# Feed-forward matrix: even and odd rows summed apart over 256 columns

## The chip, the cores and the metric

The kernel runs on one core of a Trainium2 chip. The metric is the device time of one launch in microseconds (us). Every run here is of one program on one core. The engines are TensorE (PE: matmuls, with their weight loads as PEld), VectorE (DVE), ScalarE (ACT), GpSimd (POOL) and SyncE (SP), which issues the loads and stores. Each engine executes its own list of instructions in order; they wait for each other by semaphores that only count up.

## The reference

The input x is 8 x 2048 rows of 512 numbers. Each row is layer-normalised, goes through a linear attention (elu + 1 on queries and keys, one key-value matrix per head and batch), a projection, a residual and two layer norms, and is added to x. Then comes the part that the change touches:

```python
w = jax.lax.complex(w_freq_real, w_freq_imag)      # 512 x 512
x_freq = jnp.fft.fft(x, axis=-1)
y_freq = jnp.einsum('bnd,do->bno', x_freq, w)
y = jnp.real(jnp.fft.ifft(y_freq, axis=-1))
return y + bias
```

This is linear in x, so it is one real 512 x 512 matrix M: y = x M + bias. The kernel makes M once, on the chip, from w, and then uses it for all 128 row tiles. The layer norm behind it lets the kernel centre every row of M.

## The kernel before

The 16384 rows are 128 tiles of 128 rows, in 32 groups of four. Step t of the main loop does the first stage (normalise, transpose, queries, keys, key times x sums) of group t and the second stage (attention output, norms, feed-forward) of group t - 4. The lists of each engine are written out by hand, in an order fixed for each engine on its own.

Products that matter for precision are done as three fp32r matmuls of a high and a low half (split_product, L1641 to L1643). The products that make M are plain float32 matmuls; each is shown in the trace as two records, two passes over the moving columns.

M is made in the setup and in step 1 (step_open(0) and step_open(1), L1808), by these functions:

- fold(k), k = 0 to 7 (L1042), on VectorE. wr and wi arrive with their columns in the order 0 to 256, 511 down to 257. Sums and differences of mirrored columns give w_cos and w_sin, 4 x 512 columns each. Folds 0 to 3 use wr, 4 to 7 wi. Two of each four copy one column of each of four blocks.
- dft_product(n), n = 0 to 3 (L1784), on TensorE: w_cos times cos plus w_sin times sin, 128 rows of the result at a time, 8 float32 matmuls of 512 columns into PSUM bank 6.
- left_col(n), left_half(n) (L1080, L1084), on VectorE: subtract the last column from the whole block and put it in s_T.
- m_product(n) (L1795), on TensorE: 4 float32 matmuls of 512 columns, s_T times right_half, again into bank 6.
- m_stats, m_moments, m_centre (L1100 to L1114), on VectorE: centre each row and divide by 512; m_bias (L1116) adds the bias row to the last block. m_high (L597, ScalarE) and m_low (L1122, VectorE) split the result into w_m.

All eight products use bank 6, so each waits until the one before has been read: dft_product(n) for st_ok n, m_product(n) for mc_ok n. Between them stand the first-stage operations of group 1: project_q and project_k (12 matmuls each), outer_kx (12) and transposes (first_stage_turns). The ScalarE work beside them is relu_q, exp_q, relu_k, exp_k, k_high, x1_high, x1t_hi and make_x1f; the VectorE work q_feature, k_feature, k_low, x1t_low, stats_1, moments_1; GpSimd makes the row scales (scales_1) and x1_low. fb_stats, fb_moments and fb_centre (L1088 to L1098) centre the bias.

The constants cos and sin (dft, 2 x 1024 KB) and one more block (dft_mid, 256 KB, held in gamma_bc) are loaded on SP's queue (L217 to L221), then the spread matrix, bd, beta and two blocks of wd. Then SP waits for all folds, loads the bias (fb), does the loads of step 1, waits for the last m_product (L267), loads gamma and goes on with step 2. make_spread and share_bd (L1126, L1130) need spread and bd; in VectorE's list they stand before left_col(0).

Of the kernel before, what the change touches and what calls it, by code (L numbers as in the profile page):

```python
# [5 lines left out]
P = 128  # L6
D = 512
# [45 lines left out]
def build(nc, x, wq, wk, wv, wd, rows, bd, gamma, beta, wr, wi, fbias, dft, dft_mid, consts, spread_f, out):  # L53
    with ExitStack() as ctx:
# [65 lines left out]
        mid, spread_sb = gamma_bc, z_f  # L120
# [20 lines left out]
        def z_bank(u, s):  # L141
# [3 lines left out]
        wr_in, wi_in, cos_in, sin_in, cst_in, wq_in, wk_in, wv_in, mid_in, spread_in, fb_in, bd_in, bc_in = (  # L145
            sem(n) for n in "wr_in wi_in cos_in sin_in cst_in wq_in wk_in wv_in mid_in spread_in fb_in bd_in bc_in".split())
        row_in = sems("row_in", 3)
        folded, wless, wsplit_hi, wsplit_lo, m1_ps, col_ok, st_ok, m2_ps, ms_ok, mm_ok, mc_ok, mb_ok, m_hi_ok, m_lo_ok, fb_ok, misc_ok, setup_pool = (
            sem(n) for n in ("folded wless wsplit_hi wsplit_lo m1_ps col_ok st_ok m2_ps ms_ok mm_ok mc_ok mb_ok m_hi_ok m_lo_ok "
# [27 lines left out]
        def _(sp):  # L177
# [43 lines left out]
            sp.dma_start(mid[:], dft_mid).then_inc(mid_in, 16)  # L221
# [276 lines left out]
        def _(act):  # L498
# [259 lines left out]
            k_high(3)  # L758
            relu_q(4)
            x1_high(4)  # L760
            exp_q(4)
            make_x1f(8)
            relu_q(5)
# [5 lines left out]
            make_x1f(10)  # L769
            relu_q(7)  # L770
# [3 lines left out]
            k_high(4)  # L774
            x1t_hi(8)
            relu_k(5)
            exp_k(5)
            k_high(5)
            m_high(0)
            x1_high(6)  # L780
            x1t_hi(9)
            make_x1f(11)
            relu_k(6)
            exp_k(6)
            k_high(6)
            x1t_hi(10)
            m_high(1)
            x1_high(7)
            relu_k(7)
            exp_k(7)  # L790
            k_high(7)
            x1t_hi(11)
            m_high(2)
            m_high(3)
# [69 lines left out]
        def _(dve):  # L864
# [177 lines left out]
            def fold(k):  # L1042

                w, even, odd = (wr_sb, w_cos, w_sin) if k < 4 else (wi_sb, w_sin, w_cos)
# [986 lines left out]
```

## Time and profile before

| | us |
|---|---|
| three runs | 2195.4, 2199.61, 2199.67 |
| median | 2199.61 |
| the profiled execution | 2198.03 |
| its span (first to last instruction) | 2196.2 |
| TensorE busy in the span | 2097.0 (95%) |
| VectorE | 1617.7 (74%) |
| ScalarE | 982.2 (45%) |
| GpSimd | 969.7 (44%) |

Busy time is the time in which an engine has an instruction under way. Matmuls are pipelined, and their records overlap; what one costs is the distance from one start to the next. The granted clock (PEclk) is the share of full TensorE clock that was granted in a stretch. A float32 matmul counts as two.

### The profile page before, as it was taken

How to read it: one execution, taken by the hardware profiler on the slowest of the kernel's cores; microseconds unless marked ns; L12 is line 12 of the kernel's file. 1: busy time of each engine (PE TensorE's matmuls, PEld its weight loads, DVE VectorE, ACT ScalarE, POOL GpSimd, SP SyncE). 2: the span in 40 equal slices, each digit the busy share in tenths (PEclk: the TensorE clock that was granted, in tenths of full speed). 3: DMA queues.
4: the chain of work that ended last, by engine and by line, in shares of the span. 5: the costliest groups of instructions: out<-in, count | busy, mean ns of one | idle time of the engine just before them, and what ended most of it. 6: DMA issues, size and time to landing. Idle time of an engine off the chain costs nothing.

```text
span 2196.2 us, 28665 instructions
## 1 busy us (share of the span) xinstructions
PE 2097.0 (95%) x9568; PEld 1648.8 (75%) x9568; DVE 1617.7 (74%) x2774; ACT 982.2 (45%) x1751; POOL 969.7 (44%) x1799
## 2 busy tenths in 40 slices
PE   6999999999999999999999999999999999997776
PEld 4677678777778777877787777787777777785555
DVE  5343777778777877778777787778777787766786
ACT  4245454444444444444544444444444444442222
POOL 2112354535445454444545454444544444542444
PEclk9999999999999999999999999999999999998899
DMA  6010111121111111121111111111111211111111
GB/s 219 25 29 29 56 41 58 49 68 59 45 52 58 54 53 58 49 73 43 44 53 58 63 53 58 44 58 54 58 49 58 68 44 53 44 34 44 43 58 43
DMA packets 65184, 120.81 MB, mean 55 GB/s; under 512 B 6928, under 2 KB 7056, under 8 KB 65040
## 3 DMA queue, kind: packets, MB, share of 16 engines
q1 hardware_dynamic: 65040, 118.99, 17.4%
q8 instruction: 78, 1.28, 0.3%
q14 instruction: 66, 0.54, 0.1%
HBM read 85.41 MB, written 33.55 MB: 54 GB/s over the span
## 4 chain that ended last, share of the span: by engine, by line
PE 50%; DVE 26%; POOL 14%; issue 6%; ACT 3%; DMA 0%; ACTq 0%; DVEq 0%; POOLq 0%
PE bank L1641 14%; PE bank L1643 14%; PE bank L1642 14%; POOL q_hl L329 3%; DVE late L992 2%; DVE late L1017 2%; DVE bn L869 2%; DVE late L1039 2%; POOL r L283 2%; DVE k_f L895 2%; DVE x_T L881 2%; DVE bnu L1005 1%; DVE late L963 1%; PE bank L1765 1%; DVE late L999 1%
## 5 line engine op out<-in xcount | busy, mean ns | idle before, releaser
L322 POOL TENSOR_TENSOR x_hl<-x1f,x_hl 128x512 fp32r<-128x512 f32 x128 | 165.7, 1295 | 219.9 <-ACT x_hl L500 219.9
L1641 PE MATMUL bank<-w_m,x_T 128*128 128x512 f32 x512 | 213.3, 417 | 35.8 <-DVE x_T L1033 35.8
L329 POOL TENSOR_TENSOR q_hl<-q_T,q_hl 128x512 fp32r<-128x512 f32 x128 | 165.9, 1296 | 181.7 <-ACT q_hl L500 180.8
L1641 PE MATMUL bank<-kvw,q_hl 128*128 128x512 f32 x512 | 209.5, 409 | 11.8 <-POOL q_hl L329 8.3
L1641 PE MATMUL bank<-x_T,w_qT 128*128 128x512 f32 x512 | 210.8, 412 | 1.9 <-DVE x_T L881 1.4
L1641 PE MATMUL bank<-w_kT,x_T 128*128 128x512 f32 x512 | 208.4, 407 | 1.8 <-DVE q_T L889 1.8
L1643 PE MATMUL bank<-w_m,x_T 128*128 128x512 f32 x512 | 208.4, 407 | 0.0
L1642 PE MATMUL bank<-w_m,x_T 128*128 128x512 f32 x512 | 208.1, 407 | 0.0
L1641 PE MATMUL bank<-k_hl,x_hl 128*128 128x512 f32 x512 | 206.5, 403 | 1.2 <-DVE k_hl L901 1.2
L521 ACT ACTIVATE e_q<-bank 128x512 f32<-128x512 f32 x128 | 76.6, 599 | 290.2 <-PE bank L1643 257.1
L500 ACT ACTIVATE x_T<-bank 128x512 fp32r<-128x512 f32 x256 | 149.8, 585 | 125.2 <-PE bank L1765 113.6
L1642 PE MATMUL bank<-kvw,q_hl 128*128 128x512 f32 x512 | 203.7, 398 | 0.0
L1643 PE MATMUL bank<-kvw,q_hl 128*128 128x512 f32 x512 | 203.6, 398 | 0.0
L1643 PE MATMUL bank<-x_T,w_qT 128*128 128x512 f32 x512 | 201.1, 393 | 0.0
L1642 PE MATMUL bank<-x_T,w_qT 128*128 128x512 f32 x512 | 201.1, 393 | 0.0
L1643 PE MATMUL bank<-w_kT,x_T 128*128 128x512 f32 x512 | 200.9, 392 | 0.0
L1643 PE MATMUL bank<-k_hl,x_hl 128*128 128x512 f32 x512 | 200.4, 391 | 0.0
L1642 PE MATMUL bank<-k_hl,x_hl 128*128 128x512 f32 x512 | 199.5, 390 | 0.0
L1642 PE MATMUL bank<-w_kT,x_T 128*128 128x512 f32 x512 | 199.4, 389 | 0.0
L500 ACT ACTIVATE k_hl<-k_f 128x512 fp32r<-128x512 f32 x128 | 80.8, 632 | 189.1 <-DVE k_f L895 188.8
L992 DVE SCALAR_TENSOR_TENSOR late<-late,rsh,beta_bc 128x512 f32<-128x512 f32 x128 | 96.8, 756 | 88.3 <-POOL rsh L283 88.0
L591 ACT ACTIVATE junk<-bank 128x512 bf16<-128x512 f32 x128 | 75.0, 586 | 183.3 <-PE bank L1643 183.2
(126 smaller groups left out, 5020.6 us busy)
## 6 DMA issues: line engine op xcount, KB each, us to landing
xa<-x_dram SPq DMA_DIRECT2D x128, 256.0 KB, 2.8
late<-x_dram SPq DMA_DIRECT2D x128, 256.0 KB, 2.6
out_dram<-late SPq DMA_DIRECT2D x128, 256.0 KB, 2.2
w_d<-wd_dram SPq DMA_DIRECT2D x32, 256.0 KB, 2.8
q_T<-dft_dram SPq DMA_DIRECT2D x2, 1024.0 KB, 6.8
q_T<-wq_dram SPq DMA_DIRECT2D x1, 1024.0 KB, 8.2
kx_T<-wk_dram SPq DMA_DIRECT2D x1, 1024.0 KB, 5.4
late<-wr_dram SPq DMA_DIRECT2D x1, 1024.0 KB, 8.7
```

The lines of the kernel that those rows point to most:

```text
L283: return pool.tensor_tensor(rs, ve, mhalf[:], ALU.pow).then_inc(rs_done, 1)
L322: pool.tensor_tensor(x1_hl[:, m % 2, 1, :], x1f[:, m % 5, :], x1_hl[:, m % 2, 0, :], ALU.subtract).then_inc(x1lo_ok, 1)
L329: pool.tensor_tensor(q_hl[:, n % 2, 1, :, :], q_T[:, s % 5, :, i * P:(i + 1) * P], q_hl[:, n % 2, 0, :, :], ALU.subtract).then_inc(qlo_ok, 1)
L500: return act.activation(dst, src, ACT.Copy)
L521: act.activation(e_q[:], mm_ps[m % 2][:], ACT.Relu, scale=-1.0).then_inc(rq_ok, 1)
L591: act.activation(junk[:], y_bank(n)[:], ACT.Square, accum_out=ssq[:, n % 2:n % 2 + 1]).then_inc(ysq_ok, 1)
L869: dve.bn_stats(bn1[:, j, :], xa[:, j, :]).then_inc(bn1_ok, 1)
L881: dve.tensor_tensor(x1_T[:, 1, :, i * P:(i + 1) * P], t_ps[:].rearrange("p (c n) -> p c n", c=C), x1_T[:, 0, :, i * P:(i + 1) * P], ALU.su ...
L992: dve.scalar_tensor_tensor(out=h[:, j, :], in0=h[:, j, :], scalar=rsh[:, j:j + 1], in1=beta_bc[:], op0=ALU.mult, op1=ALU.add).then_inc(a_o ...
L1641: pe.matmul(dst, left_hi, right_hi, start=start, stop=False, **kw)
L1642: pe.matmul(dst, left_hi, right_lo, start=False, stop=False, **kw)
L1643: return pe.matmul(dst, left_lo, right_hi, start=False, stop=stop, **kw)
```

## The change

A cosine of an even frequency, and a sine too, has period 256 in its column; of an odd frequency it changes its sign there. So a sum over all frequencies at column n + 256 is the even part minus the odd part at column n. The change sums the even frequencies into columns 0 to 255 of bank 6 and the odd ones into columns 256 to 511, each over 256 columns only, and then adds and subtracts the two. Both the left product and the right one are done so. The host puts rows (even first, then odd) and columns of wr and wi in a matching order and divides the right factor (back, 512 x 256) by 512.

Since an instruction of VectorE now needs both halves, ScalarE first copies the odd half into odd_sb (odd_left, odd_matrix), and VectorE does scalar_tensor_tensor twice: bank minus column plus odd, bank minus column minus odd. The folds become ten. gamma has its own place from the start, and SP's wait for the last product goes. Some VectorE and ScalarE instructions of step 1 change places. The core of the diff, with the host's part and renamed semaphores left out:

```diff
-        cosm, sinm, w_cos, w_sin = q_T[:, 2], q_T[:, 3], q_T[:, 4], kx_T
+        halves = lambda a: a.rearrange("p c (h n) -> p (c h) n", n=D // 2)
+        cosm, sinm, w_cos, w_sin = halves(q_T[:, 2, 0:2]), halves(q_T[:, 2, 2:4]), q_T[:, 4], kx_T
+        backm, odd_sb = halves(q_T[:, 3, 0:2]), halves(q_T[:, 3, 2:3])
...
-            sp.dma_start(mid[:], dft_mid).then_inc(mid_in, 16)
+            sp.dma_start(backm, chunked(back)).then_inc(back_in, 16)
...
-            sp.wait_ge(folded, 8)
+            sp.dma_start(gamma_bc[:], gamma.partition_broadcast(P)).then_inc(bc_in, 16)
+            sp.wait_ge(folded, 10)
             sp.dma_start(fb, fbias.partition_broadcast(P)).then_inc(fb_in, 16)
             step_inner(1)
-            sp.wait_ge(m2_ps, C)
-            sp.dma_start(gamma_bc[:], gamma.partition_broadcast(P)).then_inc(bc_in, 16)
...
+            def odd_left(n):
+                act.wait_ge(m1_ps, n + 1)
+                wait(act, st_ok, n - 1)
+                copy(odd_sb[:, n % 2, :], banks[6][:, half:D]).then_inc(odd1_ok, 1)
+
+            def odd_matrix(n):
+                act.wait_ge(m2_ps, n + 1)
+                if n < 2:
+                    act.wait_ge(st_ok, C - 1 + n)
+                else:
+                    act.wait_ge(mc_ok, n - 1)
+                copy(odd_sb[:, n % 2, :], banks[6][:, half:D]).then_inc(odd2_ok, 1)
...
+                first = k < 5
+                w, plus, minus = (wr_sb, w_cos, w_sin) if first else (wi_sb, w_sin, w_cos)
...
+                if k % 5 == 0:
+                    made = dve.tensor_copy(plus[:, :, 0:2], w[:, :, 0:2])
                 else:
+                    a, b, c = (2, P + 1, 2 * P) if k % 5 < 3 else (2 * P, 3 * P, D)
+                    low, high = w[:, :, a:b], w[:, :, b:c]
...
             def left_col(n):
-                dve.wait_ge(m1_ps, n + 1)
-                dve.tensor_copy(cols[:, n:n + 1], banks[6][:, LAST:D]).then_inc(col_ok, 1)
-
-            def left_half(n):
+                dve.wait_ge(odd1_ok, n + 1)
+                dve.tensor_tensor(cols[:, n:n + 1], banks[6][:, half - 1:half], odd_sb[:, n % 2, half - 1:half],
+                                  ALU.subtract).then_inc(col_ok, 1)
+
+            def left_even(n):
+
                 dve.wait_ge(col_ok, n + 1)
-                dve.tensor_scalar(s_T[:, n, :], banks[6][:], cols[:, n:n + 1], None, ALU.subtract).then_inc(st_ok, 1)
+                dve.scalar_tensor_tensor(out=s_T[:, n, 0:half], in0=banks[6][:, 0:half], scalar=cols[:, n:n + 1],
+                                         in1=odd_sb[:, n % 2, :], op0=ALU.subtract, op1=ALU.add).then_inc(sa_ok, 1)
+
+            def left_odd(n):
+
+                dve.wait_ge(sa_ok, n + 1)
+                dve.scalar_tensor_tensor(out=s_T[:, n, half:D], in0=banks[6][:, 0:half], scalar=cols[:, n:n + 1],
+                                         in1=odd_sb[:, n % 2, :], op0=ALU.subtract, op1=ALU.subtract).then_inc(st_ok, 1)
...
             def dft_product(n):
                 o = slice(n * P, (n + 1) * P)
                 wait(pe, st_ok, n)
...
+                pe.wait_ge(folded, 10)
+                pe.wait_ge(cos_in, 16)
+                pe.wait_ge(sin_in, 16)
+                for h in range(2):
+
+                    for part, (left, right) in enumerate(((w_cos, cosm), (w_sin, sinm))):
+                        for j in (2 * h, 2 * h + 1):
+                            mm = pe.matmul(banks[6][:, h * half:(h + 1) * half], left[:, j, o], right[:, j, :],
+                                           start=(part == 0 and j == 2 * h), stop=(part == 1 and j == 2 * h + 1))
                 mm.then_inc(m1_ps, 1)
 
             def m_product(n):
...
+                for h in range(2):
+                    for j in (2 * h, 2 * h + 1):
+                        mm = pe.matmul(banks[6][:, h * half:(h + 1) * half], s_T[:, j, o], backm[:, j, :],
+                                       start=(j == 2 * h), stop=(j == 2 * h + 1))
                 mm.then_inc(m2_ps, 1)
```

m_stats and m_moments become the statistics of the even half (the odd parts of a row's two halves cancel in its mean), and m_centre becomes m_even and m_odd in the same form as left_even and left_odd. Their order in step 1:

```diff
             k_feature(7)
+            m_stats(2)
             k_low(7)
-            m_stats(2)
             m_moments(2)
-            m_centre(2)
             x1t_low(11)
+            m_even(2)
+            m_odd(2)
             m_low(2)
```

In VectorE's list the wr folds stand as fold(0), moments_1(4), fold(1), fold(2), q_feature(0), fold(3), stats_1(5), fold(4), moments_1(5), and the wi folds, 5 to 9, all behind x1t_low(5); make_spread and share_bd move up behind k_low(2). fb_stats stands between left_even(0) and left_odd(0). In ScalarE's list odd_left(0) follows k_high(3), odd_left(1) make_x1f(8), odd_left(2) make_x1f(10), odd_left(3) k_high(4); odd_matrix(n) follows exp_k(5 + n) for n up to 2, ahead of k_high(5 + n), and odd_matrix(3) stands before m_high(3); x1_high(7) comes before m_high(1).

## Rows read from the trace of the kernel before

**Rows 1.** The page: busy time, share of the span and instructions of each engine.

```profile
PE 2097.0 (95%) x9568; PEld 1648.8 (75%) x9568; DVE 1617.7 (74%) x2774; ACT 982.2 (45%) x1751; POOL 969.7 (44%) x1799
```

**Rows 2.** Windows: stretch, busy us (instructions) of the five engines, PEclk, DMA share, GB/s.

```profile
24.80:29.20 4.40, 4.38 (x10) 3.47 (x11) 2.42 (x2) 1.91 (x1) 0.00 (x0) 1.00 0.65 239
...
60.70:136.80 76.10, 76.10 (x258) 47.02 (x257) 27.27 (x51) 21.73 (x36) 9.12 (x16) 1.00 0.05 15
...
1960.00:2196.20 236.20, 175.75 (x715) 131.40 (x713) 174.21 (x299) 60.55 (x117) 101.58 (x200) 0.89 0.15 46
```

**Rows 3.** Chain of waits: start us, us on the chain, what.

```profile
60.90 6.87 PE bank L1791 x16
...
107.92 3.44 PE bank L1801 x8
...
216.83 3.65 PE bank L1713 x32
```

**Rows 4.** By source line: engine, op, names, count: ns min/median/max, starts, form.

```profile
L1791 PEld LDWEIGHTS bank<-q_T x32: 187/190/190, 60.5 to 100.3; 128*128 128x128 f32 x32
```

**Rows 5.** Timeline of TensorE, around products 0 and 1: start us, us, what.

```profile
67.83 0.40 PE L1642 MATMUL bank<-x_T,w_qT 128*128 128x512 f32 x1
...
70.11 0.39 PE L1643 MATMUL bank<-x_T,w_qT 128*128 128x512 f32 x1
70.34 3.59 PE L1791 MATMUL bank<-q_T 128*128 128x512 f32 x8
```

**Rows 6.** Lines by form: line, engine, op, shapes, count; busy us, mean ns.

```profile
L963 DVE SCALAR_TENSOR_TENSOR late<-late,r,bank 128x512 f32<-128x512 f32 x128 | 94.8, 741 | 62.7 <-PE bank L1643 62.6
...
L911 DVE SCALAR_TENSOR_TENSOR ksum_h<-bank,cst 128x128 f32<-128x128 f32 x8 | 2.2, 280 | 0.0
...
L500 ACT ACTIVATE kx_T<-bank 128x512 f32<-128x512 f32 x16 | 8.7, 596 | 9.7 <-PE bank L1643 9.7
...
L500 ACT ACTIVATE w_qT<-q_T 128x2048 fp32r<-128x2048 f32 x1 | 1.9, 1911 | 3.6 <-DVE q_T L1072 3.6
```

**Rows 7.** Timeline of VectorE behind product 0.

```profile
67.80 0.16 DVE L1082 COPY cols<-bank 128x1 f32<-128x1 f32 x1 [5.61 <-PE bank L1791]
68.00 0.75 DVE L1086 TENSOR_SCALAR late<-bank,cols 128x512 f32<-128x512 f32 x1
68.66 0.68 DVE L1090 BATCH_NORM_STATS2 bns<-late 128x6 f32<-128x512 f32 x1
```

**Rows 8.** Timeline of ScalarE, then of TensorE, around right product 2.

```profile
127.33 0.63 ACT L537 ACTIVATE k_f<-k_f 128x512 f32<-128x512 f32 x1
...
126.50 1.88 PE L1801 MATMUL bank<-q_T,late 128*128 128x512 f32 x4
...
133.15 1.88 PE L1801 MATMUL bank<-q_T,late 128*128 128x512 f32 x4
```

**Rows 9.** Timeline of ScalarE: its next wait for TensorE after the last product.

```profile
144.95 0.60 ACT L521 ACTIVATE e_q<-bank 128x512 f32<-128x512 f32 x1 [3.49 <-PE bank L1643]
```

**Rows 10.** Timelines of VectorE, GpSimd and TensorE around the folds.

```profile
30.38 1.20 DVE L1054 TENSOR_TENSOR q_T<-late 128x1020 f32<-128x1020 f32 x1
...
55.87 1.26 DVE L1056 COPY kx_T<-late 128x4 f32<-128x4 f32 x1
...
30.54 1.08 POOL L281 TENSOR_SCALAR ve<-mv 128x1 f32<-128x1 f32 x1 [10.35 <-DVE mv L875]
...
55.77 1.33 POOL L322 TENSOR_TENSOR x_hl<-x1f,x_hl 128x512 fp32r<-128x512 f32 x1 [5.10 <-ACT x_hl L500]
...
35.93 0.47 PE L1641 MATMUL bank<-x_T,w_qT 128*128 128x512 f32 x1 [0.44 <-DVE q_T L889]
```

**Rows 11.** DMA queue: a wait; an issue; KB each and median us to landing.

```profile
SPq L268 <- PE bank L1801: 48.9, 1, 48.9
...
43.14 1.23 SPq L222 DMA_DIRECT2D z_f<-spread_f_dram  x1
...
z_f<-spread_f_dram SPq DMA_DIRECT2D x1, 256.0 KB, 8.5
```

More of the change, by code:

```diff
@@ L50, in inner, with build @@
     return group_ok(s) and s % 4 != 0
-def build(nc, x, wq, wk, wv, wd, rows, bd, gamma, beta, wr, wi, fbias, dft, dft_mid, consts, spread_f, out):
+def build(nc, x, wq, wk, wv, wd, rows, bd, gamma, beta, wr, wi, fbias, dft, back, consts, spread_f, out):
     with ExitStack() as ctx:
@@ L758, in _ @@
             k_high(3)
+            odd_left(0)
             relu_q(4)
@@ L1042, in fold @@
             def fold(k):
-                w, even, odd = (wr_sb, w_cos, w_sin) if k < 4 else (wi_sb, w_sin, w_cos)
-                low, high = w[:, :, 1:half], w[:, :, half + 1:]
+                first = k < 5
+                w, plus, minus = (wr_sb, w_cos, w_sin) if first else (wi_sb, w_sin, w_cos)
                 dve.wait_ge(wsplit_lo, 2)
-                if k < 4:
+                if first:
                     dve.wait_ge(wr_in, 16)
@@ L1339, in _ @@
             fold(1)
+            fold(2)
             q_feature(0)
-            fold(2)
             fold(3)
             stats_1(5)
+            fold(4)
             moments_1(5)
@@ L1786, in dft_product @@
                 wait(pe, st_ok, n)
-                for part, (left, right) in enumerate(((w_cos, cosm), (w_sin, sinm))):
-                    pe.wait_ge((cos_in, sin_in)[part], 16)
-                    pe.wait_ge(folded, 8)
-                    for j in range(C):
-                        mm = pe.matmul(banks[6][:], left[:, j, o], right[:, j, :], start=(part == 0 and j == 0),
-                                       stop=(part == 1 and j == C - 1))
+                pe.wait_ge(folded, 10)
[6 more added lines that the diff above has]
+                                           start=(part == 0 and j == 2 * h), stop=(part == 1 and j == 2 * h + 1))
                 mm.then_inc(m1_ps, 1)
@@ L1984, in constants @@
     d = 512
-    jk = np.outer(np.arange(d), np.arange(d)) % d
-    cos, sin = np.cos(2 * np.pi * jk / d), np.sin(2 * np.pi * jk / d)
-    dft = np.stack([cos, sin]).astype(np.float32)
-    dft_mid = np.concatenate([cos[d // 2:d // 2 + 1], sin[1:P]]).astype(np.float32)
+    n = np.arange(d // 2)
+    turn = lambda f: 2 * np.pi * (np.outer(f, n) % d) / d
+    halves = np.concatenate([np.arange(0, d, 2), np.arange(1, d, 2)])
+    dft = np.stack([np.cos(turn(halves)), np.sin(turn(halves))]).astype(np.float32)
+    even, odd = np.arange(2, d // 2, 2), np.arange(1, d // 2, 2)
+    back = np.concatenate([np.cos(turn(np.array([0, d // 2]))), np.cos(turn(even)), np.sin(turn(even)),
+                           np.cos(turn(odd)), np.sin(turn(odd))])
+    back = (back / d).astype(np.float32)
     own = np.tile((np.arange(P) // 32)[:, None] == np.arange(HR)[None, :] // REP, (1, 4))
@@ L1996, in constants @@
     heads = heads & (np.arange(P) % REP < 2)[:, None]
-    return dft, dft_mid, np.ascontiguousarray(consts), np.ascontiguousarray(heads.astype(np.float32))
+    return dft, back, np.ascontiguousarray(consts), np.ascontiguousarray(heads.astype(np.float32))
 def kernel(**inputs):
@@ L2006 @@
     x = np.ascontiguousarray(a["attn_input_tensor"]).reshape(-1, 512)
-    dft, dft_mid, consts, spread_f = constants()
+    dft, back, consts, spread_f = constants()
     arrays = {"x": x}
```

102 lines of the change are left out of this document (59 added, 43 removed).

## The prediction, made before the change was run

> **What bounds the kernel now.** I read the page first. TensorE is busy 95% of the span [rows 1], so its queue is the first suspect, but busy shares hide which wait ends last. So next came the windows by stretch [rows 2]. The kernel has four parts: a start up to 60.7 us; the stretch from 60.7 to 136.8 us, which holds the eight products of the feed-forward matrix between first-stage work of group 1; the steady steps; and a tail from about 1960 us. In the stretch the reader is to see 76.10 us busy out of 76.10 for TensorE, against 27.27 for VectorE, 21.73 for ScalarE and 9.12 for GpSimd. Here the time is the sum of what TensorE is given, and all other engines have two thirds of their time free. The chain of waits agrees: every left product (L1791) stands in it whole, 6.87 us for 16 passes, four times, and every right product (L1801) whole, 3.44 us for 8 passes, four times [rows 3]. Eight products, 4 x 6.87 + 4 x 3.44 = 41.2 us, all on the path.
>
> A plain float32 matmul is shown as two records, each one pass over the moving columns. 6.87 / 16 = 0.429 us is the distance from one pass to the next, and that is the price of one; a record by itself is longer and overlaps its neighbours.
>
> **The change, part by part.**
>
> *The products.* Before, a left product is 8 matmuls of 512 columns (16 passes) and a right one 4 (8 passes). After, they have the same number of matmuls, of 256 columns each: 4 x 16 + 4 x 8 = 96 passes stay, and only their width changes. The trace has no float32 pass of 256 columns. One bound is half of 0.429 = 0.215 us. The nearest narrower row is the 128-column one of kv_blocks (L1713): 32 passes in 3.65 us, 0.114 each [rows 3], a little over a quarter of 0.429, so there is a small part that does not shrink. A line through both points gives 0.114 + 128 x (0.429 - 0.114) / 384 = 0.219 us at 256. The other bound is a pass that streams as long as this one would: the fp32r matmul of 512 columns, of which ten spacings take 70.11 - 67.83 = 2.28 us, 0.228 each [rows 5]. Could the weight loads, whose number stays, set the pace? A load of 128 columns shows 190 ns [rows 4], but the passes of kv_blocks have as many loads of that size and still come every 0.114 us [rows 3], so loads overlap one another and a 0.219 pass hides them. I take 0.219, since it rests on the same kind of matmul: 96 x (0.429 - 0.219) = 20.2 us less. Bounds: 19.3 (0.228) and 20.6 (0.215).
>
> The Trainium skill ("TensorE: Matmul & The Clock Gate", Back-to-back issue gap) has N / 2.4 GHz plus 2.5 ns as the spacing of matmuls. As an estimate by that page, a pass that streams 256 columns at two cycles each would take 0.216 us and the saving would be 20.5 us. The traced 0.429 for 512 columns agrees with the page.
>
> *What each left piece now needs.* Before: the one-column copy (0.16 us) and the subtraction (0.75) on VectorE [rows 7]. After: a ScalarE copy of the odd half out of PSUM, the column, and two scalar_tensor_tensor of 256 columns. ScalarE copies take 596 ns for 512 columns and 1911 for 2048 [rows 6], so 0.86 ns a column: some 0.38 us for 256. On VectorE a scalar_tensor_tensor from PSUM took 280 ns for 128 and about 741 for 512 columns [rows 6]: 0.43 us for 256. With gaps of 0.04 us (67.80 + 0.16 to 68.00 [rows 7]) that is 0.42 + 0.20 + 0.47 + 0.47 = 1.6 us until the bank is free, against 1.0. Which comes later than TensorE wants it? The tightest is piece 0: the bias row's stats (0.68) stand between its two halves in the queue, so 2.2 to 2.3 us [rows 7]. The left product is through at 60.90 + 6.87 = 67.77 [rows 3], and the next one starts at 70.34 [rows 5], 2.57 us later, with project_q(0) between. So nothing is waited for, with 0.3 us to spare; if the bias row were still on its way it would show here, but its load is issued once the folds are done, which is earlier than before. Between the other left products stand two or three such blocks of 12 matmuls (2.7 us each), and before the first right product transposes and one block, 3.1 us against 1.6: no cost. The extra 0.4 us on ScalarE and 0.1 us on VectorE for each piece lie in idle time: 54 and 49 us of the 76 are free [rows 2]. Behind the new ScalarE wait for a product stand the rectifier and exponential of the next feature; TensorE has finished each product before it finishes the projection they need, except where a product comes last (right products, next).
>
> *The right pieces.* Here the projection of a key tile ends, the right product follows, and ScalarE gets the copy of the odd half between exp_k and k_high. k_high is held until the copy is through. The tightest place is piece 2, because only transposes and one outer_kx lie before the last product. Taken from its start S = 126.50 [rows 8]: exp_k ends at S + 1.46; the product, 3.44 in the chain [rows 3] with some 0.16 for its last results, and now 8 x 0.21 = 1.68 shorter, ends at S + 1.92; the copy at S + 2.33; k_high at S + 2.9, k_low (0.69) at S + 3.6, the low half of the last transposes (0.69) at S + 4.3, the two halves of the centring at S + 4.75 and S + 5.2. The last product would start at 133.15 - 126.50 - 1.68 = S + 4.97 [rows 8]. So TensorE waits 0.25 us there. Pieces 0 and 1 have a projection more between them (2.7 us) and don't wait. Bounds for all added waits together: 0 and, were piece 0 of the left and each right one 0.4 late as well, 1.5 us. I take 0.25.
>
> *After the last product* its chain to the bias row grows by the copy and one instruction, less the shorter stats and the folded-in 1 / D: 0.3 us. m_high(3), and relu_q(8) behind it, come 0.3 later. The cover: ScalarE next stands idle 3.49 us for TensorE [rows 9]. Without the cover it would cost 0.3. It costs nothing.
>
> *The folds.* Of eight instructions two are small copies; now ten, again two small copies, four sums or differences of 508 and four of 512 elements in place of four of 1020. Cost of the split: four more fixed parts of about 0.1 us on VectorE. But two of the one-element copies go, one of which took 1257 ns: it ran from 55.87 to 57.13 while GpSimd's x1_low ran from 55.77 to 57.10, and both ended together [rows 10]. The copy that stays is the first of its five, before GpSimd's instruction; so the wi folds end some microseconds earlier, and TensorE reaches the first product at 60.90 only, after its own queue. No gain, and cover to spare. The wr folds are on the path: GpSimd's step at 30.54 took 1.08 us beside the 1.20 us fold of 30.38: both ended near 31.6. From it hang x1f(4), q_feature(1) and TensorE's 0.44 us wait at 35.93 [rows 10]. With folds half as long GpSimd gets in 0.5 us sooner. I take 0.4 less, bounds 0.7 less and 0.3 more (two folds back to back may also hold it twice).
>
> The Trainium skill ("SBUF — State Buffer", Who interferes with whom) says that a VectorE instruction with two SBUF inputs and a GpSimd one that reads SBUF fully block each other for the whole instruction. These rows agree. By the rule alone the sum would gain the 0.4 above; by the row of a copy alone it would gain nothing more.
>
> *Loads.* dft is two 512 KB loads in place of two of 1024, back 512 KB in place of 256, gamma moves up before the folds. What is ahead of spread and bd gets smaller by 256 KB. Both are now read behind k_low(2), where the copy of 55.87 [rows 10] stood; spread was issued at 43.14 and took 8.5 us [rows 11], so it was there at 51.6: 4 us spare. Both dft loads are now waited for before the first pass; the second is issued just ahead of spread, so it too is there some 9 us before 60.9. SP's wait for the last product goes, where it had held the next x loads for 48.9 us [rows 11]; but xa(12) is read behind q_feature(8), which waits for TensorE: nothing gained.
>
> *The sum,* made on the profiled run of 2198.03 us (span 2196.2 and 1.83 around it): -20.2 - 0.4 + 0.25 = -20.3, so 2177.7, with a span near 2175.9. The median shown is 1.6 above that run, so 2179.3 from there. I forecast 2178.
>
> **The rivals.**
> 1. *Late handovers*: the copy through ScalarE is late at every product. For it: three engines now take turns on one bank, and ScalarE's queue is strictly in order. Against: the slack above. Price: seven handovers late by 1 us each: 2177.7 + 7 = 2185.
> 2. *Loads come out*: a weight load no longer hides behind the shorter pass. A load's own time is at most the 0.114 us of a 128-column pass [rows 3]; on top of 0.215 that makes 0.329, so 96 x 0.100 = 9.6 saved instead of 20.2: 2188. Against it: in the 128-column passes themselves load and stream fit into 0.114 together. The Trainium skill ("TensorE: Matmul & The Clock Gate", The mechanism) has loads overlap running matmuls only where the row groups differ, which would bring this rival; those whole-array passes disagree.
> 3. *The width isn't the price*: passes stay near 0.429. Then only the waits are left: 2198 to 2200. Against it speaks again 0.114 at 128 columns.
> 4. *Slower: the clock drops in the stretch.* With TensorE waiting between short products, its clock falls to the lower of its two levels (1.2 and 2.4 GHz) for most of the new 56 us stretch. For it: in the window from 24.8 us, when TensorE had only begun its projections, it ran 10 matmuls in 4.38 busy us, 0.44 each, although the granted clock in that row is 1.00, against 0.228 later [rows 2, 5]. Against: a wait of 0.44 us at 35.93 [rows 10] leaves the later spacing at 0.23. Price: up to 56 us more, less 20: 2234. It decides from 25 us of stretch at half speed.
>
> Also the tail, untouched, ran at a granted 0.89 [rows 2], and the three runs lie 4.3 us apart; that goes into the range, 3 us to either side.
>
> **How the numbers follow.** The forecast 0.87; rival 1 0.05; rival 2 0.03; rivals 3 and 4 0.02 each; 0.01 for small mishaps that leave it within 0.2%. About 0.2%, 4.4 us, is what a measurement tells here. Faster: forecast and rivals 1 and 2, 0.95. Same: 0.03. Slower: rival 4, 0.02. Range: with every term at its high end (0.9 for the passes, 0.7 for the folds, 1.25 for the waits) the forecast is 2180.6, with every one at its low end (0.4, 0.3, 0.25) 2176.8; 3 us for the tail and the spread make it 2173.8 to 2183.6, and I widen it to 2172 to 2185, which takes in rival 1.
>
> **What would show it.** The passes of dft_product and m_product: 64 and 32, at 0.215 to 0.228 us spacing, left product near 3.5 and right near 1.75 us in the chain. The stretch from the first left to the end of the last right product near 56 us, TensorE busy in all but 0.3. A wait of TensorE for VectorE before the last right product. GpSimd's step near 30.5 shorter than 1.08. The forecast is wrong if the passes are over 0.25 us, if TensorE is idle more than 2 us in the stretch, or if the time from the last product to the end changes by over 3 us.

## The result, and the profile after

| | before | after |
|---|---|---|
| median, us | 2199.47 (4 runs, 2195.4 to 2199.67) | 2179.31 (4 runs, 2177.68 to 2181.62) |
| the profiled execution | 2198.03 | 2177.68 |
| its span | 2196.2 | 2175.9 |

The ratio of the medians is 0.9913, with a 95% interval of 0.9896 to 0.9931. The medians lie 20.2 us apart, the spans 20.3, where the sum of the prediction has 20.3. Faster, as forecast; the interval of the ratio stands for 15 to 23 us less.

The page of the kernel after: busy time, share of the span and instructions of each engine.

```profile
PE 2076.5 (95%) x9568; PEld 1649.4 (76%) x9568; DVE 1618.4 (74%) x2784; ACT 984.2 (45%) x1759; POOL 971.8 (45%) x1799
```

Against [rows 1] TensorE has the same 9568 records and is busy 20.5 us less; its weight loads, as many as before, are unchanged (1649.4 against 1648.8). VectorE has ten instructions more and takes 0.7 us more, ScalarE has the eight copies, 2.0 us more.

The chain of waits after: start us, us on the chain, what. It answers to [rows 3].

```profile
60.53 3.45 PE bank L1841 x16
...
93.91 1.73 PE bank L1852 x8
...
114.37 1.97 PE bank L1852 x8
```

The left product stands at 3.45 us in all four places (6.87 before), the first three right ones at 1.73 (3.44). 3.45 / 16 = 0.2156 us a pass. The last right product has 1.97: its passes behind the first are spaced as the others, but it begins behind a wait.

The window after: stretch, busy us (records) of TensorE, weight loads, VectorE, ScalarE, GpSimd, granted clock, DMA share, GB/s. It runs from the start of the first product to the second matmul behind the last one; the same two events lie at 60.74 and 136.82 us before.

```profile
60.37:116.41 56.04, 55.84 (x259) 46.97 (x258) 27.21 (x55) 23.70 (x44) 9.12 (x16) 1.00 0.07 19
```

So the stretch took 76.08 us before and 56.04 after: 20.04 less. The stretch began 0.37 us earlier (60.37 against 60.74), and from its end to the end of the kernel it was 2059.38 us before and 2059.49 after. 20.04 + 0.37 - 0.11 = 20.3: the gain lies where the products are, and none of it was given back later. The granted clock is 1.00 in the stretch, the upper of the two levels (2.4 GHz), as before [rows 2].

The timeline of TensorE after, around products 0 and 1 and the last two: start us, us, what, and in brackets the idle time ahead of it and who ended it.

```profile
60.37 1.02 PE L1841 MATMUL bank<-q_T 128*128 128x256 f32 x4
...
66.56 1.02 PE L1841 MATMUL bank<-q_T 128*128 128x256 f32 x4
...
109.07 1.89 PE L1852 MATMUL bank<-q_T,late 128*128 128x256 f32 x8
...
114.37 1.97 PE L1852 MATMUL bank<-q_T,late 128*128 128x256 f32 x8 [0.20 <-DVE late L1152]
...
116.41 0.40 PE L1691 MATMUL bank<-x_T,w_qT 128*128 128x512 f32 x1
```

From product 0 to product 1 it is 6.19 us, 9.60 before [rows 5]. The only wait of TensorE for a handover in the stretch is the one at 114.37.

### The profile page after: what moved, and what is told of

Read it like the earlier page. It is cut to its first block, busy times and chain, and to the rows that moved or that the text cites. A ratio compares the mean times of both kernels' runs of the same rounds, so it can differ in the third digit from the quotient of the medians.

```text
span 2175.9 us, 28690 instructions
## 1 busy us (share of the span) xinstructions
PE 2076.5 (95%) x9568; PEld 1649.4 (76%) x9568; DVE 1618.4 (74%) x2784; ACT 984.2 (45%) x1759; POOL 971.8 (45%) x1799
## 4 chain that ended last, share of the span: by engine, by line
PE 50%; DVE 26%; POOL 14%; issue 6%; ACT 4%; DMA 1%; ACTq 0%; DVEq 0%; POOLq 0%
PE bank L1690 15%; PE bank L1692 14%; PE bank L1691 14%; POOL q_hl L330 3%; DVE late L1014 2%; DVE late L1039 2%; DVE bn L891 2%; DVE late L1061 2%; DVE late L985 2%; DVE k_f L917 2%; DVE x_T L903 2%; DVE bnu L1027 1%; POOL r L284 1%; PE bank L1814 1%; DVE bnh L992 1%
```

## The experiments

Each is one edit of the kernel after, except where the text names the kernel before or puts one edit on top of another. Ten kernels ran, on three chips, each chip with its own runs of the kernel before: their median was 2200.23 us (13 runs) beside the products made twice, the width of 128 and the left products alone; 2200.13 (11) beside the repeated copies and SP's wait; 2198.13 (7) beside the folds, the two orders and the quarters.

### Is it the columns or the number of matmuls?

*Every product made twice.* Both halves of a product are summed once more, with the first sums overwritten.

```diff
-                for h in range(2):
+                for h in (0, 1, 0, 1):
```

(in dft_product and m_product)

> The changed kernel with every one of its eight products done twice (the second starts the sums afresh, so the values stay): 192 passes of 256 columns in place of 96, handovers and everything else as in the changed kernel. Theory (a pass costs its width, 0.216 us in the trace of the changed kernel, and TensorE's queue is the bound): 96 x 0.216 = 20.7 us more than the changed kernel (2179.3), so 2200.0, left products 6.9 and right ones 3.45 us in the chain. Rival (the gain came from the turns at the bank, the loads or the order of the other work, not from the pass width): it stays at 2179 to 2185.

Measured: 2199.98 us (10 runs, 2198.25 to 2202.48), a ratio to before of 0.9999 (0.9989 to 1.0008). Its chain of waits:

```profile
60.69 6.91 PE bank L1841 x32
...
107.88 3.46 PE bank L1852 x16
```

96 passes more, and 20.7 us over the kernel after: 0.2155 us each. With 192 passes it has twice the matmuls and weight loads of the kernel before and the same number of columns, and takes the same time. Every pass counts whole, so the products set the time in this stretch from their first to their last.

*The same columns in passes half as wide.* Each matmul of 256 columns becomes two of 128.

```diff
-                for h in range(2):
-
+                for c in range(4):
+                    h = c // 2
...
-                            mm = pe.matmul(banks[6][:, h * half:(h + 1) * half], left[:, j, o], right[:, j, :],
+                            mm = pe.matmul(banks[6][:, c * P:(c + 1) * P], left[:, j, o],
+                                           right[:, j, (c % 2) * P:(c % 2 + 1) * P],
```

(in dft_product; m_product likewise)

> The changed kernel with each 256-column matmul of the products cut into two of 128 columns: 192 passes of 128 columns, twice the weight loads, the same columns in all. Theory (time goes by columns, with a small fixed part): 192 x 0.114 = 21.9 against 96 x 0.216 = 20.7 us, so 1.2 us more than the changed kernel: 2180.5, spacing 0.114 us. Rival (a matmul has a price of its own, load or issue, that narrower ones keep): 96 more passes at 0.1 us or more each, 10 us more: 2189.

Measured: 2180.49 us (4 runs, 2179.62 to 2181.46), ratio 0.991 (0.9895 to 0.9925). Its chain:

```profile
60.76 3.57 PE bank L1841 x32
...
94.62 1.79 PE bank L1854 x16
```

3.57 / 32 = 0.1116 us a pass, against half of 0.2156 = 0.1078. Twice the matmuls and weight loads cost 0.12 us a left product and 0.06 a right one, 0.7 us in all. So rival 2 of the prediction falls (a load that comes out would cost on every one of these 192 passes), and rival 3 with it. These are whole-array passes, each with a load of its own whose record is 190 ns long [rows 4], and they come every 0.1116 us. The Trainium skill ("TensorE: Matmul & The Clock Gate", The mechanism) has, in its list of what overlaps, loads overlap a running matmul only where the row groups differ; the measurement decides against that line. The same section also has TensorE pull ahead a load that goes to its background weight buffer, and the measurement doesn't contradict that. What sets the last 0.004 us of a pass of 128 columns over half of 0.2156, the columns or the loads, no run tells apart.

### One part of the change alone

*The left products alone.* dft_product, the folds and the left pieces as in the kernel after; m_product, m_stats and the centring over 512 columns, with the orders of the lists and SP's wait as before. back goes to its old size and odd_sb into gamma_bc.

```diff
             def m_stats(n):

-                dve.wait_ge(odd2_ok, n + 1)
+                dve.wait_ge(m2_ps, n + 1)
...
-                dve.bn_stats(bns[:], banks[6][:, 0:half]).then_inc(ms_ok, 1)
+                dve.bn_stats(bns[:], banks[6][:]).then_inc(ms_ok, 1)
```

> One part alone: the folds, the left products over 256 columns and their handover as in the changed kernel, the right products over 512 columns with stats, centring and order as before (the right factor is 512 x 512, divided by 512 on the host). Theory: 64 passes narrower by 0.214 us, 13.7 us, and 0.4 from the folds: 2199.5 - 14.1 = 2185.4, left products 3.45 and right ones 3.44 us in the chain, no wait of TensorE in the stretch. Rival (the parts aren't additive, the left handovers cost and the right side brings most of it): 2190 or more.

Measured: 2187.53 us (4 runs, 2185.55 to 2192.44), ratio 0.9945 (0.9931 to 0.996). The chain:

```profile
61.49 3.45 PE bank L1831 x16
...
94.87 3.43 PE bank L1841 x8
```

Two thirds of the 96 passes are narrow, and 64 x (0.429 - 0.2156) = 13.7 us; the stretch, between the same two events as above, is 62.43 us long, 13.65 shorter than before. The median is 2.1 above what was expected, and the stretch has no part in that. Only the longest of the four executions has a profile (2192.44 us). It began its first product at 61.33, 1.0 us later than the kernel after, and then stood for a load of x. VectorE and TensorE, behind the stretch:

```profile
138.25 0.69 DVE L888 BATCH_NORM_STATS2 bn<-xa 128x6 f32<-128x512 f32 x1 [3.90 <-DMA xa<-x_dram]
...
139.59 0.65 PE L1680 MATMUL bank<-w_kT,x_T 128*128 128x512 f32 x1 [2.20 <-DVE q_T L908]
140.03 0.63 PE L1681 MATMUL bank<-w_kT,x_T 128*128 128x512 f32 x1
```

TensorE stood 2.20 us there, where it stood 1.01 in the kernel after and 0.97 before. Behind this wait eight matmuls come every 0.43 us instead of 0.23, which costs 1.6 us more, and the same happens once more behind a wait of 1.95 us for a load of wd at 218 us. So about 5.3 of the 7.0 us that this execution lies above the expectation are waits and low clock outside the products. All three places come back below.

*The folds alone.* The kernel before, with each of its four folds of 1020 elements cut into two.

```diff
+                    for a, b in zip(cuts, cuts[1:]):
+                        if k % 4 == 1:
+                            made = dve.tensor_tensor(even[:, :, 1 + a:1 + b], low[:, :, a:b], high[:, :, a:b], ALU.add)
...
-            sp.wait_ge(folded, 8)
+            sp.wait_ge(folded, 12)
```

> The kernel before with its four large folds cut in two each and nothing else changed (the small copies stay). Theory (GpSimd's row scale gets in between the shorter folds): its step near 30.5 us takes some 0.55 instead of 1.08 us, and the first product starts 0.4 us earlier, near 60.3. Rival (which of VectorE and GpSimd gets in first is chance): the first product starts anywhere from 60.3 to 61.4 us, as it did at 61.33 in the run with the left part alone.

Measured, one run: 2198.32 us, its span 2196.5. If the theory holds, GpSimd's step is shorter and TensorE's first product comes sooner. VectorE and GpSimd of this kernel around the wr folds:

```profile
30.63 1.27 DVE L1059 TENSOR_TENSOR q_T<-late 128x508 f32<-128x508 f32 x2
...
32.52 2.39 DVE L1061 TENSOR_TENSOR kx_T<-late 128x508 f32<-128x508 f32 x2
...
30.80 0.55 POOL L281 TENSOR_SCALAR ve<-mv 128x1 f32<-128x1 f32 x1 [10.35 <-DVE mv L875]
...
32.63 1.73 POOL L322 TENSOR_TENSOR x_hl<-x1f,x_hl 128x512 fp32r<-128x512 f32 x1
```

The step fell from 1.08 [rows 10] to 0.55 us, as the theory has it. But the first product began at 61.28, 0.54 later than before instead of 0.4 sooner: the next fold pair and GpSimd's x1_low, 0.1 us apart, now hold each other, 2.39 us for two folds that take 1.27 alone. The halved fold moves the collision; it doesn't remove it.

### The handovers between the engines

*Each copy of the odd half made three times,* each waiting for the one ahead of it.

```diff
-                copy(odd_sb[:, n % 2, :], banks[6][:, half:D]).then_inc(odd1_ok, 1)
+                for i in range(3):
+                    made = copy(odd_sb[:, n % 2, :], banks[6][:, half:D])
+                    if i < 2:
+                        made.then_inc(more_ok, 1)
+                        act.wait_ge(more_ok, 2 * n + i + 1)
+                made.then_inc(odd1_ok, 1)
```

(odd_matrix likewise)

> The changed kernel with each of ScalarE's eight copies of the odd half made three times, one waiting for the other: some 0.86 us more from every product to the reading of its bank. Theory (the handovers have the slack read from the trace: 0.4 us at left piece 0, none at right piece 2, more elsewhere): TensorE waits 0.4 us before dft_product(1) and 1.2 us before the last m_product, 1.3 us more in all than the changed kernel: 2180.6. Rival (late handovers, each of seven counts): 7 x 0.86 = 6 us more: 2185.

Measured: 2179.98 us (4 runs, 2179.19 to 2181.61), ratio 0.9914 (0.9897 to 0.9931). TensorE's waits for a handover in the stretch are two:

```profile
67.83 1.13 PE L1852 MATMUL bank<-q_T 128*128 128x256 f32 x4 [0.27 <-DVE late L1128]
...
116.58 1.97 PE L1863 MATMUL bank<-q_T,late 128*128 128x256 f32 x8 [1.02 <-DVE late L1163]
```

Two copies more are some 0.8 us (0.39 us each in the kernel after), and five of the seven handovers take them without a wait. 0.27 + 1.02 - 0.20 = 1.1 us more than in the kernel after, where the medians are 0.7 apart, which is too little to tell from nothing. So the slack that the prediction counted is there, and rival 1 falls with room to spare.

*Twelve times,* which makes six of the seven handovers late.

```diff
-                for i in range(3):
+                for i in range(12):
```

> The same with twelve copies each, 4.7 us more per handover, so that TensorE stands idle for 1 to 5 us at most of the seven. Theory (waits add, slack by slack: 4.3, 0, 1.1, 3.3, 1.8, 2.2, 4.8 us, and 2 after the last product): 19.5 us more than the changed kernel, 2199, and the matmuls between the waits keep their spacing of 0.216 and 0.227 us. Rival (with such gaps the clock goes to its lower level, as rival 4 of the prediction has it): spacing 0.43 us after the gaps, 20 to 50 us more on top, 2220 or above.

Measured: 2205.25 us (8 runs, 2203.15 to 2207.64), ratio 1.0023 (1.0012 to 1.0033), 6 us above the expectation. The waits are about those that were worked out; something else is not. TensorE's products 1, 3, 4, 5 and 7, and then the windows around three of them and around the fourth left product (columns as above, granted clock third from the end):

```profile
71.47 1.96 PE L1852 MATMUL bank<-q_T 128*128 128x256 f32 x4 [4.01 <-DVE late L1128]
73.22 1.91 PE L1852 MATMUL bank<-q_T,kx_T 128*128 128x256 f32 x4
74.93 1.09 PE L1852 MATMUL bank<-q_T 128*128 128x256 f32 x4
...
94.81 1.13 PE L1852 MATMUL bank<-q_T 128*128 128x256 f32 x4 [0.83 <-DVE late L1128]
...
104.81 2.88 PE L1863 MATMUL bank<-q_T,late 128*128 128x256 f32 x8 [3.10 <-DVE late L1128]
...
115.22 1.97 PE L1863 MATMUL bank<-q_T,late 128*128 128x256 f32 x8 [0.82 <-DVE late L1163]
...
136.34 3.62 PE L1863 MATMUL bank<-q_T,late 128*128 128x256 f32 x8 [4.10 <-DVE late L1163]
```

```profile
71.00:77.00 6.00, 5.53 (x18) 4.57 (x19) 2.35 (x7) 1.14 (x3) 2.23 (x4) 0.72 0.14 39
...
93.00:97.00 4.00, 3.17 (x15) 2.43 (x14) 3.08 (x7) 2.95 (x7) 1.01 (x3) 1.00 0.00 0
104.00:108.00 4.00, 3.19 (x10) 2.63 (x11) 1.92 (x4) 1.40 (x4) 0.00 (x0) 0.72 0.01 4
...
136.00:141.00 5.00, 4.66 (x14) 3.73 (x15) 0.89 (x2) 1.57 (x4) 0.00 (x0) 0.66 0.00 0
```

Behind the wait of 4.01 us the first eight passes come every 0.43 us (71.47 to 73.22 to 74.93) and the rest again every 0.216; the granted clock of that window is 0.72. Behind the waits of 0.83 and 0.82 us it stays at 1.00. So TensorE ran at the lower of its two levels (1.2 GHz) for some passes behind each long wait. In the chain the four products behind long waits (the fourth is product 6, behind 2.31 us) take 5.41, 2.90, 2.97 and 3.63 us instead of 3.45 and three times 1.73: 6.3 us, about the 6 us missed. This is rival 4's mechanism, and it is real; in its stretch of products the kernel after has no wait long enough to set it off, since its only one is 0.20 us.

The length of a wait doesn't decide it alone. In the same run a wait of 2.41 us at 150.60 has passes every 0.23 us behind it. In all twelve profiled kernels, before and after among them, TensorE waits 1.84 to 2.10 us for a load of wd some 200 to 235 us from the start. In four of them (the width of 128, the left products alone, the twelve copies, the order below) several matmuls behind it come every 0.43 us, which costs 1.6 us; in the other eight none does.

### Waits named in the prediction

*x1t_low(11) behind m_odd(2)* in VectorE's list, so that the bank is free before the last product is wanted.

```diff
             m_moments(2)
-            x1t_low(11)
             m_even(2)
             m_odd(2)
+            x1t_low(11)
             m_low(2)
```

> The changed kernel with x1t_low(11) behind m_odd(2) on VectorE instead of ahead of m_even(2). Theory (the 0.6 us of x1t_low(11) is what makes the centring late for the last product): TensorE's wait before the last m_product goes, and from the third m_product's start to the last one's it takes 4.95 instead of 5.30 us. Rival (the copy or the turn between the engines is the cause): the distance stays above 5.2.

TensorE, the last two products:

```profile
109.98 1.89 PE L1852 MATMUL bank<-q_T,late 128*128 128x256 f32 x8
114.92 1.89 PE L1852 MATMUL bank<-q_T,late 128*128 128x256 f32 x8
```

The wait is gone, and the distance is 4.94 us against 5.30 in the kernel after: 0.36 less. The one run took 2182.76 us, more than the kernel after. The edit isn't the cause: it began its first product at 61.28 instead of 60.37, and a load of x came late:

```profile
131.50 0.69 DVE L891 BATCH_NORM_STATS2 bn<-xa 128x6 f32<-128x512 f32 x1 [4.01 <-DMA xa<-x_dram]
...
132.84 0.50 PE L1690 MATMUL bank<-w_kT,x_T 128*128 128x512 f32 x1 [2.31 <-DVE q_T L911]
...
133.80 0.63 PE L1690 MATMUL bank<-w_kT,x_T 128*128 128x512 f32 x1
134.23 0.63 PE L1691 MATMUL bank<-w_kT,x_T 128*128 128x512 f32 x1
```

The spans are 5.0 us apart: 0.9 at the start, 1.3 in this wait, and twice 1.6 for the low clock, once in the passes of 0.43 us shown here (granted clock 0.83 from 130 to 140 us) and once behind the wait for wd at 211 us. That is 5.4 us, and the gain at the last product goes off it.

*SP's wait for the last product put back,* ahead of step 2.

```diff
             step_inner(1)
+            sp.wait_ge(m2_ps, C)
```

> The changed kernel with SyncE's wait for the last m_product put back ahead of the loads of step 2. Theory (the next x tile is read behind q_feature(8), the wait is hidden): the same time and the same idle time of TensorE before project_k(8), about 1 us. Rival (the early loads brought part of the gain): 1 us or more slower than the changed kernel's trace.

Measured, one run: 2180.7 us, span 2178.9. The same load and the same wait as in the order above:

```profile
131.82 0.69 DVE L892 BATCH_NORM_STATS2 bn<-xa 128x6 f32<-128x512 f32 x1 [4.08 <-DMA xa<-x_dram]
...
133.16 0.50 PE L1691 MATMUL bank<-w_kT,x_T 128*128 128x512 f32 x1 [2.36 <-DVE q_T L912]
```

With the wait 2.36 us, without it 1.01 (the kernel after) and 2.31 (the order above); the kernel before, with the wait, 0.97. The idle time goes with how long VectorE waited for the load of x (2.71 and 2.69 us in the kernels after and before, 4.01 and 4.08 in these two), and not with SP's wait. One run doesn't settle a difference of a microsecond, but nothing here speaks for a cost of this wait.

### Two versions that go further

*The order of steps 2 and 3.* The load above stands in the path because VectorE's list has stats_1(m + 6), which reads a fresh x, ahead of q_feature(m + 2), which TensorE needs now. On top of the order of the last product, the two change places while there is no second stage beside them.

```diff
-                stats_1(m + 6)
+                if t > 3:
+                    stats_1(m + 6)
                 q_feature(m + 2)
+                if t <= 3:
+                    stats_1(m + 6)
```

> The changed kernel with that order, and in steps 2 and 3 stats_1(m + 6) behind q_feature(m + 2) on VectorE, so that q_feature no longer stands behind the wait for an x load. Theory: 0.4 us from the order and twice 1.0 us of TensorE's idle time before project_k: 2.4 us less than the changed kernel, 2176.9, and none of TensorE's waits for q_feature near 131 and 167 us. Rival (the key tile's projection is then held by something as late): 2179.

Measured: 2175.31 us (4 runs, 2173.89 to 2176.72), ratio 0.9898 (0.9882 to 0.9915). TensorE's waits for q_feature near 131 and 167 us (1.01 and 0.60 us in the kernel after) are gone. The ratio is 0.0015 under that of the kernel after, 3.3 us where 2.4 were expected; the intervals overlap, so that step alone is not certain.

*The even half once more.* Frequencies that are 2 mod 4 change their sign at column n + 128. The even half is split into these and the multiples of 4, over 128 columns each, and VectorE joins them with a sum and a difference into e_sb before it does what it did. That also frees the bank sooner. Folds become 14. It has both orders above.

```diff
-                for h in range(2):
-
+                for a, b, js in ((0, P, (0,)), (P, half, (1,)), (half, D, (2, 3))):
                     for part, (left, right) in enumerate(((w_cos, cosm), (w_sin, sinm))):
-                        for j in (2 * h, 2 * h + 1):
+                        for j in js:
...
+                dve.tensor_tensor(e_sb[:, n % 2, 0:P], banks[6][:, 0:P], odd_sb[:, n % 2, P:half], ALU.add).then_inc(ea_ok, 1)
+                dve.tensor_tensor(e_sb[:, n % 2, P:half], banks[6][:, 0:P], odd_sb[:, n % 2, P:half],
+                                  ALU.subtract).then_inc(ea_ok, 1)
```

> The same with the even half split once more: frequencies divisible by four and the other even ones are summed apart over 128 columns, the odd ones over 256. Four matmuls of each left product and two of each right one have 128 columns; two tensor_tensor of 128 columns per product join the two quarters, and the bank is free once these have read it. Theory: 48 passes at 0.112 instead of 0.216 us, 5.0 us less than the kernel with the better order: 2171.9, left products 2.6 and right ones 1.3 us in the chain. Rival (the longer handover and the lock between VectorE and GpSimd eat it): 2175 to 2177.

Measured: 2169.99 us (4 runs, 2169.52 to 2170.76), ratio 0.9873 (0.9859 to 0.9888). The chain:

```profile
60.88 2.62 PE bank L1859 x16
...
90.93 1.31 PE bank L1870 x8
```

Half the passes of a product are 128 wide now: 3.45 to 2.62 and 1.73 to 1.31, 4 x 0.83 + 4 x 0.42 = 5.0 us, and 5.3 lie between the two medians. TensorE waits for no handover of a product. This is the fastest version, 28 us under the kernel before and, by the ratios, 9 under the one after, and its interval lies wholly below that of the kernel after.

## Why the prediction came out right

The forecast was 2178 us, and 2177.7 for the profiled execution; measured were 2179.31 and 2177.68. The mechanism is the predicted one: the same 96 passes at half the width, whole in the path, and one short wait before the last product. That the sum meets the profiled execution to a tenth is luck. The passes gave 0.3 us more than was put in, the last product cost 0.2 more, and the 0.4 of the folds is no gain that can be counted on.

*The passes* (predicted 20.2 us, at 0.219): measured at 0.2156, so 96 x (0.429 - 0.2156) = 20.5, the largest term and 0.3 too small. The line through 0.114 and 0.429 took the fixed part of a pass from the 128-column row of kv_blocks, and that row is a little dearer (3.65 / 32 = 0.114) than the same width in this stretch (0.1116). With 0.1116 the line gives 0.2174, so half of the miss is that row; the rest is that the price isn't a straight line in the width, and 256 columns lie almost at half of 512. The upper bound, 0.228 from the fp32r matmul of 512 columns, is 0.012 dearer than the pass that it stood for; it is no measure for a float32 pass.

The Trainium skill ("TensorE: Matmul & The Clock Gate", Back-to-back issue gap) gave 0.216 and 20.5 as an estimate; the trace agrees with it to the digit at 256 columns, and at 128 columns its 0.109 is 0.002 under the trace.

*The left pieces* (predicted: 1.6 us in all, 2.2 to 2.3 for piece 0, 0.3 to spare, no wait). Behind product 0, ScalarE and VectorE:

```profile
64.03 0.39 ACT L501 ACTIVATE q_T<-bank 128x256 f32<-128x256 f32 x1 [3.59 <-PE bank L1841]
...
64.64 0.48 DVE L1111 SCALAR_TENSOR_TENSOR late<-bank,cols,q_T 128x256 f32<-128x256 f32 x1
65.04 0.68 DVE L1122 BATCH_NORM_STATS2 bns<-late 128x6 f32<-128x512 f32 x1
65.64 0.47 DVE L1117 SCALAR_TENSOR_TENSOR late<-bank,cols,q_T 128x256 f32<-128x256 f32 x1
```

The copy took 0.39 us (0.38 estimated), the two instructions 0.48 and 0.47 (0.43 estimated), and the bank is free at 66.11, 2.08 behind the start of the copy. Product 1 starts at 66.56, so 0.45 us were to spare. No wait, as predicted; and the copies made three times show that this place is the tightest of the left ones, since they brought a wait of 0.27 us there and at no other left product.

*The right pieces* (predicted: 0.25 us before the last product, none elsewhere). That wait came, at that place and by that chain. VectorE behind right product 2:

```profile
111.42 0.43 DVE L1137 BATCH_NORM_STATS2 bns<-bank 128x6 f32<-128x256 f32 x1 [0.16 <-ACT q_T L501]
111.95 0.69 DVE L923 TENSOR_TENSOR k_hl<-k_f,k_hl 128x512 fp32r<-128x512 f32 x1
...
112.66 0.66 DVE L903 TENSOR_TENSOR x_T<-bank,x_T 128x512 fp32r<-128x512 f32 x1
113.23 0.47 DVE L1147 SCALAR_TENSOR_TENSOR late<-bank,mvs,q_T 128x256 f32<-128x256 f32 x1
113.74 0.48 DVE L1152 SCALAR_TENSOR_TENSOR late<-bank,mvs,q_T 128x256 f32<-128x256 f32 x1
```

From the start of right product 2, at 109.07, the chain ends at 114.22, 5.15 us later (5.2 predicted), and with the order changed the last product starts after 4.94 (4.97 predicted). So both ends of the subtraction were right; left out were the 0.15 us from the end of VectorE's instruction to the start of the product, at 114.37. The starts lie 5.30 us apart against 4.94, so 0.36 were lost there. The profile calls 0.20 of it idle, because the record ahead is 0.16 us longer than the usual distance between starts. From the start of the last product to the second matmul behind it are 2.04 us, 1.95 with the order changed: another 0.09. The handover cost 0.45 in all, and the term was rightly placed and 0.2 too small. With 20.5 for the passes that is the 20.04 by which the stretch shrank.

*The folds* (predicted 0.4 us less, bounds 0.7 less and 0.3 more). This is the step that doesn't hold. GpSimd's step shrank as said (from 1.08 to 0.55 us in every kernel with the large folds cut in two, to 0.28 with fourteen folds), and in the profiled execution the first product came 0.37 sooner. But eight of the other kernels have the same instructions up to there as the kernel after, and their first products begin at 60.53, 60.59, 61.09, 61.11, 61.21, 61.28, 61.28 and 61.33; with the folds alone it was 61.28, and before 60.74. The 0.37 is one draw from a spread of a microsecond, not a gain. The difference comes from the next pair. GpSimd's x1_low and VectorE's fold of the kernel after:

```profile
32.35 0.71 DVE L1079 TENSOR_TENSOR q_T<-late 128x512 f32<-128x512 f32 x1
...
33.58 1.18 DVE L1081 TENSOR_TENSOR kx_T<-late 128x512 f32<-128x512 f32 x1
...
32.47 1.74 POOL L323 TENSOR_TENSOR x_hl<-x1f,x_hl 128x512 fp32r<-128x512 f32 x1
```

and of the kernel with x1t_low(11) moved, which is the same up to there:

```profile
32.86 1.58 DVE L1079 TENSOR_TENSOR q_T<-late 128x512 f32<-128x512 f32 x1
...
32.60 1.29 POOL L323 TENSOR_TENSOR x_hl<-x1f,x_hl 128x512 fp32r<-128x512 f32 x1
```

In the first VectorE is in by 0.12 us and GpSimd is held; in the second GpSimd is, by 0.26, and the fold takes 1.58 instead of 0.71. The first product is then 0.9 us later. The Trainium skill ("SBUF — State Buffer", Who interferes with whom) has these two kinds of instruction block each other fully, and the trace agrees in both orders; the prediction used the rule for one pair and didn't ask which pair would be next.

*The loads and SP's wait* (predicted: nothing). Nothing in the stretch waits for a load, and putting SP's wait back changed nothing that the load of x doesn't explain. The prediction looked at xa(12), which is read behind q_feature(8). What it left out is xa(14), which stats_1 reads ahead of q_feature(10): in both kernels TensorE stands about 1 us for it near the start of step 2, and up to 2.4 in other runs.

*The rivals.* Late handovers: excluded by the rows (one wait of 0.20 us in the stretch) and by the copies made three times. Loads that come out: excluded by 0.2156 us a pass and by the width of 128. Width isn't the price: excluded by 0.2156 us a pass and by the products made twice. The clock: the granted clock stayed at 1.00, so it didn't happen; that it was possible was right, but no run came near its price of 56 us. In the kernel with twelve copies four long waits gave 6 us, over and above the waits themselves.

*What stays open.* Why some runs of one kernel are 3 to 5 us longer than others. Three things account for up to 5.4 us between two profiles of almost the same kernel: 0.9 at the folds, 1.3 at the load of x, and 1.6 for each of the two times that the clock falls behind a wait of about 2 us. Why it falls behind a wait of 2.01 us in one run and not behind 2.10 in another, no run here shows.

## What to carry to other kernels

Where a stretch has TensorE busy throughout and its product in the chain of waits whole, halving the columns of its matmuls halved their time here, down to 128 columns, with as many matmuls and weight loads as before. A symmetry of the factor that costs VectorE and ScalarE a few instructions more for each product is then a gain of its full size, and could be taken once more. Before counting on it, walk the chain that frees the bank, in the order of each engine's list, against the start of the next product: it gave the one wait that came. A term below a microsecond that hangs on which of two engines reaches SBUF first is chance and not a gain. And before a median of four runs is explained by the edit, look in the profile for waits and a low clock outside the stretch that was edited.

## What the runs showed of the hardware

- A float32 pass takes 0.2156 us at 256 columns and 0.1116 at 128, next to 0.429 at 512, with a weight load for each pass. Half of 512 columns costs 0.5% over half, and half of 256 columns 3.5%.
- An fp32r matmul of 512 columns took 0.228 us, 6% more than a float32 pass of 256.
- In the stretch of products, behind TensorE's waits of 2.31, 3.10, 4.01 and 4.10 us, passes came at double distance for a while, with a granted clock of 0.66 to 0.72 in windows of 4 to 6 us, and behind 1.02 us and less they didn't. Outside it, behind waits of 1.84 to 2.41 us, they did in six cases (1.95, 2.01, 2.08, 2.09, 2.20 and 2.31 us) and didn't in ten (1.84 to 2.10, 2.36 and 2.41 us), so the length of the wait doesn't decide it alone.
- VectorE's fold of 512 elements takes 0.71 us alone and 1.58 behind a GpSimd instruction that reached SBUF 0.26 us sooner; which of the two is first changed from run to run of the same instructions, and the first product began at 60.37 to 61.33 us.
- The same 256 KB load of x kept VectorE waiting 2.71 us in one run, 3.90, 4.01 and 4.08 in three others.
